# A twelve-stage Perceiver kernel: the slot attention's transfers in pieces and in another order, with idle TensorE products taken out in seven places and put in in thirteen

### Which function is being tuned?

```python
def _L0_xattn_ref(slots, P, Wq, Wk, Wv, gru_wi, gru_wh, gru_bi, gru_bh, slot_norm_w, input_norm_w):
    Pn = rmsnorm(P, input_norm_w)                 # P: the context, 12544 x 256
    k_proj, v_proj = Pn @ Wk.T, Pn @ Wv.T
    for _ in range(3):
        q = rmsnorm(slots, slot_norm_w) @ Wq.T
        scores = q @ k_proj.T * d ** -0.5
        attn = softmax(scores, axis=-2)           # over the slots
        attn = attn / (sum(attn, axis=-1) + EPS)
        slots = gru_cell(attn @ v_proj, slots, gru_wi, gru_wh, gru_bi, gru_bh)
    return slots
```

### What does the change do?

In the slot attention, the transposed context is fetched in one transfer for each group (in two only for group 2), issued once both halves of the group two before are scored. The rows' loads have another order. `patt` is fetched in four pieces, after the exponentials of groups 3, 5, 7 and 9 of the second pass, and `quant_up` after those of group 0; VectorE's quantising starts one group later. In the parametric attention the quantising pieces are placed otherwise (`Q_SPLIT`). `idle_products` are put in, taken out or changed in number in the stages below. The arithmetic that leads to the output is the same.

```diff
@@ -114,8 +114,13 @@
...
         eng.dma_start(self.buf(name), self.T[f"w_{name}"]).then_inc(self.arrived[name], 16)
+    def fetch_piece(self, eng, name, i, pieces):
+        spec, at = HOMES[name]
+        n = width(spec) // pieces
+        eng.dma_start(self.region[:, at + i * n:at + (i + 1) * n], self.T[f"w_{name}"][:, i * n:(i + 1) * n]).then_inc(self.arrived[name], 16)
+
     def wait(self, eng, name):
-        eng.wait_ge(self.arrived[name], 16)
+        eng.wait_ge(self.arrived[name], 16 * PIECES.get(name, 1))
@@ -240,8 +245,10 @@
...
 ACT_ROWS = 4
 ROWS_SENT = 4
-ROWS_AT = {1: [1], 2: [2], 3: [3, 4], 4: [5, 6], **{n: [n + 2] for n in range(5, GROUPS - 2)}}
+ROWS_AT = {1: [1, 2], **{n: [n + 1] for n in range(2, 6)}, 6: [7, 8], **{n: [n + 2] for n in range(7, GROUPS - 2)}}
+PATT_AT = (3, 5, 7, 9)
 BANK_TILES = (range(0, 4), range(4, TILE))
+SPLIT_GROUP = 2
@@ -324,6 +331,12 @@
...
             return slice(g * TILE, (g + 1) * TILE)
+        def sent_parts(n):
+            return BANK_TILES if n % GROUPS == SPLIT_GROUP else (range(TILE),)
+
+        def transfers(n, s):
+            return sum(len(sent_parts(m)) > s for m in range(n % 2, n + 1, 2))
+
         def rows_in(g):
             return st(f"rows_in{g % (ROWS_SENT + 1)}")
@@ -339,9 +352,9 @@
...
                 for n in range(SLOT_ITERS * GROUPS):
                     g, b = n % GROUPS, n % 2
-                    for s, part in enumerate(BANK_TILES):
+                    for s, part in enumerate(sent_parts(n)):
                         if n >= 2:
-                            sp.wait_ge(st("scored"), 2 * (n - 2) + s + 1)
+                            sp.wait_ge(st("scored"), 2 * (n - 2) + (s + 1 if g == SPLIT_GROUP else 2))
                         keys = slice(part[0] * P, part[-1] * P + P)
                         sp.dma_start(ctxT[:, b, :, keys], T["ctxT"][g:g + 1, :, :, keys].rearrange("o p c m -> p (o c) m")).then_inc(st(f"ctxT_in{b}{s}"), 16)
@@ -369,7 +382,8 @@
...
                     b = n % 2
                     for s, part in enumerate(BANK_TILES):
-                        pe.wait_ge(st(f"ctxT_in{b}{s}"), (n // 2) * 16 + 16)
+                        if s < len(sent_parts(n)):
+                            pe.wait_ge(st(f"ctxT_in{b}{s}"), 16 * transfers(n, s))
                         if n >= 2:
                             pe.wait_ge(st("exp"), 2 * (n - 2) + s + 1)
@@ -407,6 +421,7 @@
...
                     pe.matmul(update, slotsT[:, k], wh[:, k, D:2 * D], start=False, stop=False)
+                idle_products(pe, K, scores[:, 1536:2048], 2)
                 K.weights.wait(pe, "slots")
                 fold_qk(0)
@@ -501,15 +516,16 @@
...
                     if it == 0:
                         squares(0)
-                    if it == 1:
-                        K.weights.fetch(act, "patt")
-                        act.wait_ge(st("squares_act"), ACT_ROWS * GROUPS)
-                        act.wait_ge(st("squares_dve"), (TILE - ACT_ROWS) * GROUPS)
-                        K.weights.fetch(act, "quant_up")
                     for g in range(GROUPS):
                         if g >= HELD:
                             act.wait_ge(st("attended"), it * GROUPS + g - HELD + 1)
                         exponentials(it * GROUPS + g)
+                        if it == 1 and g == 0:
+                            act.wait_ge(st("squares_act"), ACT_ROWS * GROUPS)
+                            act.wait_ge(st("squares_dve"), (TILE - ACT_ROWS) * GROUPS)
+                            K.weights.fetch(act, "quant_up")
+                        if it == 1 and g in PATT_AT:
+                            K.weights.fetch_piece(act, "patt", PATT_AT.index(g), PIECES["patt"])
                     act.wait_ge(st("reset_mm"), it + 1)
                     act.activation(gate[:, 0:D], reset, ACT.Sigmoid).then_inc(st("reset"), 1)
@@ -606,10 +622,10 @@
...
                         if g >= 1 + SLOT_LAG:
                             add(n - 1 - SLOT_LAG)
-                        if it == 1 and 3 <= g < GROUPS:
+                        if it == 1 and 4 <= g < GROUPS:
                             up.some(dve, 1)
                         if it == 2 and g < GROUPS:
-                            up.some(dve, 2 if g < 4 else 1)
+                            up.some(dve, 2 if g < 5 else 1)
                     link(dve.reciprocal(small[:, 5:6], pooled[:, D:D + 1]))
@@ -709,7 +725,7 @@
...
 UP_PIECES, Q_PIECES = 4, 4
 Q_STEPS = 7
-Q_SPLIT = (2, 4, 4, 2, 2, 3, 4, 5, 2)
+Q_SPLIT = (1, 1, 1, 7, 2, 2, 2, 2, 4, 6)
@@ -849,6 +865,7 @@
...
                 pe.wait_ge(st("v"), 1)
                 attend16(pe, K, st, "sdpa", heads, headsT, pr, prT, v, o_mm)
+                idle_products(pe, K, p_idle, 1)
                 pe.wait_ge(st("o"), 1)
                 transposes(pe, oT_mm, o, K.ident, DC).then_inc(st("oT_mm"), 1)
@@ -856,6 +873,7 @@
...
                 turn_up(1)
                 turn("p", "p_exp")
+                idle_products(pe, K, mm, 1)
                 pe.wait_ge(st("p_probsT"), 1)
                 product(pe, p_mm, [(eT["p"][:, c], W["pv"][:, c]) for c in range(DC)]).then_inc(st("p_mm"), 1)
@@ -916,6 +934,7 @@
...
                     dve.tensor_copy(eT[n][:, :], t_of[n]).then_inc(st(f"{n}_probsT"), 1)
                 inverse("v")
+                rest.some(dve, Q_SPLIT[0])
                 K.weights.wait(dve, "patt")
                 dve.wait_ge(st("kT_mm"), 1)
@@ -928,12 +947,11 @@
...
                 dve.wait_ge(st("v_mm"), 1)
                 dve.tensor_scalar(v[:, :, 0:HEAD16], v_mm.rearrange("p (h d) -> p h d", d=HEAD16), top["v"][:, 2:3], None, ALU.mult).then_inc(st("v"), 1)
+                rest.some(dve, Q_SPLIT[1])
                 maxima_vector(dve, st, "sdpa", heads, small[:, 0, :], 4)
-                rest.some(dve, Q_SPLIT[0])
                 copies_vector(dve, st, "sdpa", prT, headsT, 4)
-                rest.some(dve, Q_SPLIT[1])
+                rest.some(dve, Q_SPLIT[2])
                 outputs16(dve, link, st, o, o_mm, small[:, 1, :])
-                rest.some(dve, Q_SPLIT[2])
                 dve.wait_ge(st("oT_mm"), 1)
                 dve.tensor_scalar(oT[:, :], oT_mm, D ** -0.5, None, ALU.mult).then_inc(st("oT"), 1)
@@ -953,15 +971,17 @@
...
                     dve.wait_ge(st("f_scores"), j + 1)
                     link(dve.tensor_reduce(top["f"][:, j:j + 1], f_sc[:, j * 512:(j + 1) * 512], X_AXIS, ALU.max, negate=True))
+                    if j == 0:
+                        rest.some(dve, Q_SPLIT[7])
                 dve.tensor_tensor(top["f"][:, 2:3], top["f"][:, 0:1], top["f"][:, 1:2], ALU.min).then_inc(st("f_top"), 1)
                 link(dve.tensor_tensor(K.x, K.x, x2[:, :], ALU.add))
-                rest.some(dve, Q_SPLIT[7])
+                rest.some(dve, Q_SPLIT[8])
                 dve.wait_ge(st("f_exp"), 2)
                 link(dve.tensor_tensor(root[:, 2:3], root[:, 0:1], root[:, 1:2], ALU.add))
...
                 dve.wait_ge(st("f_probsT_mm"), 2)
                 dve.tensor_copy(efT[:, 4:8], fT_mm[:, 4:8]).then_inc(st("f_probsT"), 1)
-                rest.some(dve, Q_SPLIT[8])
+                rest.some(dve, Q_SPLIT[9])
                 dve.wait_ge(st("f_mm"), 1)
                 dve.scalar_tensor_tensor(out=K.x, in0=f_mm, scalar=root[:, 3:4], in1=K.x, op0=ALU.mult, op1=ALU.add).then_inc(st("residual"), 1)
@@ -1039,6 +1059,7 @@
...
                 pe.wait_ge(st("o_q"), 1)
                 transposes(pe, oT_mm[:, 0:QFFN].rearrange("p (c k) -> p c k", k=P), up, K.ident, QC).then_inc(st("oT_mm"), 1)
+                idle_products(pe, K, tr, 2)
                 pe.wait_ge(st("oT"), 1)
                 product(pe, mm_up[:, 0:D], [(oT[:, c], downT[:, c]) for c in range(QC)]).then_inc(st("y_mm"), 1)
@@ -1443,7 +1464,7 @@
             @block.tensor
             def _(pe):
-                idle_products(pe, K, sc, 4)
+                idle_products(pe, K, sc, 2)
                 pe.wait_ge(st("ln_done"), 1)
                 transposes(pe, T_mm[:, 0], h, K.ident, DC).then_inc(st("hT_mm"), 1)
@@ -1451,7 +1472,7 @@
...
                     last = product(pe, mm[:, lo:hi], [(hT[:, c], wqkv[:, c, lo:hi]) for c in range(DC)])
                 last.then_inc(st("qkv_mm"), 1)
-                idle_products(pe, K, sc, 14)
+                idle_products(pe, K, sc, 16)
                 pe.wait_ge(st("q"), 1)
                 for a in range(2):
@@ -1463,6 +1484,7 @@
...
                         pe.matmul(heads[:, 8 * c + 4 * j:8 * c + 4 * j + 4, :], qT[:, c], kblk[:, c, 4 * j:4 * j + 4, :],
                                   start=True, stop=True).then_inc(st("sdpa_scores"), 1)
+                idle_products(pe, K, mm, 4)
                 pe.wait_ge(st("v"), 2)
@@ -1641,7 +1663,7 @@
             @block.tensor
             def _(pe):
-                idle_products(pe, K, wide, 5)
+                idle_products(pe, K, wide, 4)
                 pe.wait_ge(st("ln_done"), 1)
                 transposes(pe, mmT, h, K.ident, DC).then_inc(st("hT_mm"), 1)
```

(19 more changed lines are left out.)

### What does the profiler show before the change?

How to read it: one execution, slowest core, us unless ns; L and a number is a source line. 1 busy time by engine, 2 the same in 40 slices (tenths; PEclk the granted TensorE clock), 3 DMA queues, 4 the chain that set the end, 5 groups by cost and what they waited for, 6 DMA issues and landing times. The chain is left out here.

```text
span 1552.4 us, 29696 instructions
## 1 busy us (share of the span) xinstructions
PE 1441.7 (93%) x11376; PEld 1097.2 (71%) x11376; DVE 929.9 (60%) x2890; ACT 765.2 (49%) x1793; POOL 80.9 (5%) x78
## 2 busy tenths in 40 slices
PE   7997999988899789999999999999998798889987
PEld 6987989965677554677777677777776695656765
DVE  4754556656666432577777777777777375444434
ACT  5854536523122131467766676667667771323222
POOL 2310000000000000200000000000000000000000
PEclk9998999997999999999999999999999998989999
DMA  9946425311247289311111111110000301407860
GB/s 295 363 148 238 152 73 172 114 41 70 113 174 279 95 317 349 138 37 37 37 37 37 37 37 37 37 37 29 10 1 2 126 2 44 189 0 265 269 252 4
DMA packets 82812, 182.30 MB, mean 117 GB/s; under 512 B 5872, under 2 KB 58608, under 8 KB 81264
## 3 DMA queue, kind: packets, MB, share of 16 engines
q1 hardware_dynamic: 81952, 171.98, 31.5%
q10 hardware_dynamic: 720, 8.42, 1.3%
HBM read 179.86 MB, written 0.52 MB: 116 GB/s over the span
## 5 line engine op out<-in xcount | busy, mean ns | idle before, releaser
L2052 ACT ACTIVATE cross_s<-cross_s,cross_shift 128x896 f32<-128x896 f32 x224 | 215.1, 1031 | 35.1 <-DVE cross_shift L2136 35.1
L2046 ACT COPY cross_eT<-cross_ring 128x512 f32<-128x512 f32 x280 | 153.2, 591 | 143.2 <-PE cross_ring L1974 143.2
L1974 PEld LDWEIGHTS cross_ring<-consts,cross_s 128*128 128x128 f32 x1568 | 169.7, 142 | 58.8 <-issue 43.6
L1974 PE MATMUL cross_ring<-consts,cross_s 128*128 128x128 f32 x1568 | 198.3, 279 | 8.7 <-ACT cross_s L2052 8.7
L2127 DVE CUSTOM_DVE_ANT_0 cross_s<-cross_scores,cross_mask,cross_top 128x448 f32<-128x448 f32 x224 | 141.3, 680 | 83.2 <-PE cross_scores L1966 83.1
L493 ACT ACTIVATE slots_probs<-slots_scores,slots_bias,ctx_rinv 128x128 f32<-128x128 f32 x294 | 130.3, 458 | 105.1 <-DVE slots_bias L535 105.0
L155 PE MATMUL slots_scores<-slots_qkT,slots_ctxT 128*128 128x128 f32 x1176 | 142.0, 280 | 8.8 <-DMA slots_ctxT<-in_ctxT 8.2
L2127 DVE CUSTOM_DVE_ANT_0 cross_s<-cross_scores,cross_mask,cross_half_max 128x448 f32<-128x448 f32 x224 | 141.3, 680 | 14.7 <-PE cross_scores L1966 14.7
L155 PEld LDWEIGHTS slots_scores<-slots_qkT,slots_ctxT 128*128 128x128 f32 x1176 | 140.7, 197 | 12.3 <-DMA slots_ctxT<-in_ctxT 9.4
L388 PE MATMUL slots_attended<-ctx_rows,slots_probs 128*128 128x257 f32 x588 | 134.2, 380 | 2.4 <-DVE slots_probs L545 1.5
L388 PEld LDWEIGHTS slots_attended<-ctx_rows,slots_probs 128*128 128x128 f32 x588 | 108.6, 190 | 17.7 <-DVE slots_probs L545 1.9
(11 more groups left out here) (805 smaller groups left out, 2111.2 us busy)
## 6 DMA issues: line engine op xcount, KB each, us to landing
ctx_rows<-in_ctx_rows SPq DMA_DIRECT2D x28, 896.0 KB, 7.7
ctx_rows<-in_moe_w SPq DMA_DIRECT2D x24, 1024.0 KB, 9.6
slots_ctxT<-in_ctxT SPq DMA_DIRECT2D x42, 512.0 KB, 4.0
slots_ctxT<-in_ctxT SPq DMA_DIRECT2D x42, 384.0 KB, 4.6
cross_ctxT<-in_ctxT SPq DMA_DIRECT2D x13, 896.0 KB, 4.7
padded_ctxT<-in_ctxT SPq DMA_DIRECT2D x12, 896.0 KB, 4.6
plain_ctxT<-in_ctxT SPq DMA_DIRECT2D x12, 896.0 KB, 4.7
local_layers<-in_w_local SPq DMA_DIRECT2D x2, 4552.0 KB, 13.8
```

The lines of the kernel that those rows point to most:

```text
L1974: last = pe.transpose(bank(("turn", u, t))[:, j * P:(j + 1) * P], s_buf[:, u % 2, j, t * P:(t + 1) * P], K.ident)
L2046: act.copy(eT[:, u % 2, t], bank(item)).then_inc(st("emptied_act"), 1)
L2052: act.activation(rows, rows, ACT.Exp, bias=shift[:, u % 2, j:j + 1], scale=SCALE).then_inc(st("exp"), 1)
```

### How fast was the old version?

| | |
|---|---|
| median of 3 runs | 1555.98 us (1551.15 to 1556.0) |
| the profiled execution | 1554.31 us, span 1552.4 us |
| PE busy (matmul) | 1441.7 us, 93% |
| DVE busy | 929.9 us, 60% |
| ACT busy | 765.2 us, 49% |
| mean granted TensorE clock | 0.974 |
| DMA | 182.30 MB, mean 117 GB/s |

### What was expected?

The prediction took TensorE to bound the slot attention, busy in nearly every 20 us stretch of it. Its terms summed as 1556 - 9 - 1 - 5 + 3 = 1544 us, range 1534 to 1553.

### What happened to the run time?

New time over old: 0.983, so faster.

| | before | changed |
|---|---|---|
| median | 1554.41 us (1551.15 to 1556.0) | 1529.51 us (1524.28 to 1533.09) |
| the profiled execution | 1554.31 us, span 1552.4 | 1533.09 us, span 1531.3 |
| PE busy, matmul records | 1441.7 us, 11376 | 1441.5 us, 11418 |
| mean granted TensorE clock | 0.974 | 0.983 |

What follows compares the result with a forecast made beforehand.

Steps and rivals of the forecast that it cites:

- The slot attention's transfers, forecast -9: Start of the slot attention's second pass: spreading the 4.2 MB weight block over four groups removes waiting and low-clock loss, -9 us.
- the whole 7.4 us wait: TensorE's wait for transposed context tiles at the start of the slot attention's second pass, claimed to go, about 7.4 us.
- The claim that the undivided transfers cost no wait: Slot attention: whole context transfers start later, but a group takes some 6.5 us and a fetch 4.6, so no wait.
- The two idle products at the start, forecast -1: Slot attention's first wait, 5.9 us for slot weights, stays; two idle products may keep the clock up just behind it, -1 us.
- The low-clock stretches of the other stages, forecast -5: Parametric attention, local and other stages: new idle products and moved Vector pieces may win back part of low-clock time, -5 us.
- The price of a product, forecast 0.4 us for each of some 30, +2 in all: All stages: some 30 added idle products, 0.4 us each, mostly fall into waits and partly don't, +2 us.
- +1 where products were removed: Places where idle products were removed: the clock may fall there, +1 us.
- VectorE's pieces in the parametric attention, part of the same -5: Parametric attention: Vector pieces moved to later waits, counted with the new idle products in -5 us over all stages.
- The other side, the low-clock stretches only moving, for 9 us lost: Idle products delay real ones, low-clock stretches only move, 9 us given back, time 1557 us; chance of slower 0.03.

### Why was the prediction too small: the idle products are worth 13 us, not 3?

The kernel fell from 1554.4 to 1529.5 us, by 24.9 us; the forecast was 12. The main cause of the measured gain is the changed idle products: alone, in the kernel before, they took 13.3 us off (1540.7 us), above all by keeping TensorE at the upper level of its clock in stages whose waits are short. The profiled execution of that kernel was 10.8 us shorter than that of the one before: 7.0 us in the local stage, 2.7 in the delta stage, 1.8 in the slot attention and 1.6 in the quantised FFN, while the parametric attention became 2.1 us longer. The changed transfers of the slot attention alone took 8.9 us off (1545.1 us). The two add up to 22.2 of 24.9 us; the difference, 2.7 us, is no larger than the uncertainty of these ratios, and the quantising pieces moved in the parametric attention are the part of the change that neither run has.

**The slot attention's transfers, forecast -9.** They alone measured -8.9 us, and in their profiled execution the stage's end moved from 325.1 to 317.8 us. That the size agrees is in part luck, as the parts do not. The forecast put all of the 9 us at the start of the second pass and let the whole 7.4 us wait go. The wait shrank to 3.6 us with the transfers alone and to 2.0 in the changed kernel, and the second pass, from one update of the slots to the next, from 109.0 to 104.4 and 102.9 us. One more fetch, 768 KB for the next stage but one, is issued after the first group of that pass, beside the context; that it is what remains of the wait is likely, but no run took it away. The rest stands in the first pass, which ended at 113.4 us against 116.6. Nothing was forecast there, and in the five kernels with both the new transfers and the idle products at the start it ends between 112.8 and 116.2 us, so this part is not shown to come from the change. The claim that the undivided transfers cost no wait was too bold: the waits for context in the first pass were 0.8 us before, 1.4 with the transfers alone and 3.0 in the changed kernel. The order of the rows changed with them, and no run separates the two.

**The two idle products at the start, forecast -1.** The first product with the slot weights starts no sooner (6.15 us against 5.93), and what the two give behind it was not measured apart.

**The low-clock stretches of the other stages, forecast -5, less 3 for the price of the products.** This is the step that failed. With the -1 for the start the forecast has -3 for all idle products and the moved pieces, where the products alone measured -13.3. The mechanism was right, the size was not: the 5 us for all stages was an allowance from two low stretches of 5 and 10 us, and was not worked out from them. In the local stage the clock had been at 0.50, the 1.2 GHz level, from 1380 to 1390 us, with 25 matmuls in those 10 us. Ten more idle products in the stage, set where TensorE would wait for ScalarE's exponentials and for the attention's output, kept it at 1.00 throughout. TensorE's waits there (total us, times, longest), before and after:

```profile
PE local_big L668 <- ACT local_pr L2756: 5.1, 4, 1.5
PE local_mm L162 <- DVE local_o L2823: 1.7, 2, 0.9
```

```profile
PE local_big L684 <- ACT local_pr L2786: 0.8, 4, 0.2
PE local_mm L167 <- DVE local_o L2853: 0.7, 2, 0.4
```

The stage went from 89.8 to 82.9 us. With those products alone taken back, it is 89.9 us again and the kernel 1536.9 us, 7.3 more than the changed one. That stage alone is worth more than the 5 us allowed for all. The delta stage's products shorten that stage too: it lasts 89.9 to 92.5 us in the five kernels that have them and 95.2 to 95.6 in the three that don't. What this is worth in the whole stays open, as the kernel with only these products taken back was as fast within 0.6 us (1530.1 us).

The groups show where such time lies, here two of the local stage and one of the multi-query attention. Before:

```profile
L155 PE MATMUL local_mm<-local_layers,local_oT 128*128 128x256 f32 x16 | 7.3, 633 | 1.6 <-DVE local_oT L2826 1.6
L2710 PE MATMUL local_mm<-local_v,local_prT 128*128 128x64 f32 x32 | 5.3, 333 | 0.0
L2902 PE MATMUL mqa_s_mm<-mqa_kT,mqa_qT 128*128 128x128 f32 x16 | 3.7, 421 | 3.6 <-DVE mqa_qT L2942 3.6
```

After (line, engine, operation, out<-in, shapes, count, then busy us, mean ns, and the idle time before with its releaser):

```profile
L2738 PE MATMUL local_mm<-local_v,local_prT 128*128 128x64 f32 x32 | 4.1, 275 | 0.0
L160 PE MATMUL local_mm<-local_layers,local_oT 128*128 128x256 f32 x16 | 4.0, 392 | 1.6 <-DVE local_oT L2856 1.6
L2932 PE MATMUL mqa_s_mm<-mqa_kT,mqa_qT 128*128 128x128 f32 x16 | 2.1, 281 | 0.6 <-DVE mqa_qT L2972 0.6
```

The output product took 633 ns for each matmul before and 392 after, and everything waits for it. VectorE's waits (total us, times, longest) show it, before and after:

```profile
DVE local_x L2828 <- PE local_mm L155: 7.4, 2, 3.9
```

```profile
DVE local_x L2858 <- PE local_mm L160: 4.2, 2, 2.1
```

This is what the forecast could have read: a mean well above that of the same shape elsewhere (256 columns take 379 to 385 ns in many groups) points to real work done at the lower level, and its excess, on the path, is what a held clock can give back. Here it is 7.3 less 4.0 us from one group of 16. The group comes once in each of the two layers, for 3.5 and 3.8 us before and 2.0 and 2.0 in the changed kernel; with the local products taken back the second takes 3.8 us again, in the stretch at 0.50, and the first, at 1.00, stays at 2.0. An excess need not come back in full: in the multi-query attention it went too (421 to 281 ns), but that stage became only 0.4 us shorter (26.2 to 25.8).

**The price of a product, forecast 0.4 us for each of some 30, +2 in all, and +1 where products were removed.** The diff puts in 39 products, at fourteen places, and takes out 18, at seven, in nine of the twelve stages: net 21, which are 42 more matmul records (11376 to 11418), two for each. The forecast took its 0.4 us from the mean of one record, 404 ns. The records overlap, so the price is the busy time of a group over its number of products. A long unbroken row of them before, and those of the local stage after:

```profile
L171 PE MATMUL quant_tr<-consts 128*128 128x256 f32 x76 | 16.6, 379 | 0.0
```

```profile
L176 PE MATMUL local_big<-consts 128*128 128x256 f32 x104 | 24.6, 383 | 1.0 <-PEq L2290 1.0
```

That is 16.6 us for 38 products, 0.44 each, and 24.6 for 52, 0.47 each: the 0.4 us of the forecast was near, by luck. The net 21 products cost some 9 us of TensorE's time by this. With them alone its busy time rose by 3.3 us (1441.7 to 1445.0), so the real work took some 6 us less, and the time fell all the same, as most products stand where TensorE would wait. The expected rise of the time did not appear; in the changed kernel not even the busy time rose (1441.5 us).

**VectorE's pieces in the parametric attention, part of the same -5.** In the kernel before, two quantising pieces, 1.8 us together, stood between the score maxima and the copies that TensorE waits for; its wait for those copies fell from 2.0 to 0.3 us. Before and after:

```profile
PE patt_scores L677 <- DVE patt_kblk L661: 2.0, 1, 2.0
```

```profile
PE patt_scores L693 <- DVE patt_kblk L677: 0.3, 1, 0.3
```

The stage lasted 53.7 us before, 49.3 after, and 54.7 with the pieces alone put back; it is 49.3 to 50.5 us in each of the three kernels with the new places and 53.7 to 55.8 in each of the five with the old. Its mean clock was 0.84 before, 0.93 after and 0.88 with the pieces put back, so the shorter wait and the clock both have a part, and no run divides them. Part of it comes back in the next stage, which takes 34.8 to 38.5 us with the new places and 34.2 to 34.3 with the products but the old places; the two stages together take 84.5 to 87.8 us with the new places and 88.8 to 90.1 with the old. Timed, the kernel with the pieces put back was at 1536.7 us, where the kernel before took 1556.0 beside it: a ratio of 0.9874 against 0.9832, some 6.5 us. But its runs reach from 1529.5 to 1538.9 us and the intervals overlap; that the placement gains in the whole kernel is likely and not shown.

**The other side, the low-clock stretches only moving, for 9 us lost.** The profiled execution of the changed kernel looks like it in small: a stretch at 0.69 at the start of the third pass where there was none, and the quantised FFN at a mean clock of 0.83, against 0.95 before, and 2.6 us longer. But in two kernels with the same code up to there, which differ only in a later stage, the start of the third pass is at 1.00 and the FFN lasts 34.8 and 34.9 us at 0.95, less than the 35.9 before. So these two are not the change's doing but differences from one execution to the next. With the products alone the parametric attention was 2.1 us longer, at a clock of 0.85 against 0.84; nothing near 9 us was given back.

The clock gives a check by a second way. The Trainium skill, "TensorE: Matmul & The Clock Gate", Terms, puts the penalty at the time at the low level times the half of the clock that is missing. Worked out from the mean clocks, an estimate with this page's rule: 0.026 of 1552.4 us is 40 us before, and 0.020 of 1541.6 us is 31 us with the idle products alone, a difference of 9 to 10 us. The trace agrees: that profiled execution was 10.8 us shorter. For the changed kernel it is 0.017 of 1531.3 us, 26 us, so 14 of the 21 us between the profiled executions.

### What carries over to other kernels?

Where TensorE is the bound and waits of one or two microseconds follow one another, compare the mean time of each group with that of the same shape in a dense stage: an excess points to work done at the lower clock level, and products with no use, placed in the waits just ahead of it, can give it back. Price a product by the busy time of its group over the number of products, not by the mean of a record, and place it where TensorE would wait anyway. Here a 4.2 MB prefetch did less harm in four pieces between the transfers of a stream than in one ahead of them; after such a division the next fetch beside the stream has to be looked at too.

### What did the runs show of the hardware?

The clock's low stretches differ from one execution to the next of the same kernel. The changed kernel's four runs took 1533.09, 1524.28, 1530.44 and 1528.57 us at mean clocks of 0.983, 0.992, 0.984 and 0.987: 8.8 us between runs with nothing changed, in the order of their clocks (the lower the clock, the longer the run). The Trainium skill, "TensorE: Matmul & The Clock Gate", Part 1, says of a kernel's start that the same kernel shows a different number of slow matmuls from run to run; the mean clocks of these runs agree with that. The traces show where: with the same code up to its end, the quantised FFN lasted 38.5, 34.8 and 34.9 us in three kernels. So a gain of a few microseconds by idle products in one stage can be seen in that stage's length in a trace, but hardly in the whole time: the delta stage was 5.7 us longer with its former products, and the kernel as fast as the changed one within 0.6 us.
